# Moving GpSimd's gram mask ahead of the last residual addition and the FP6 product

## The diff under test

In GpSimd's loop body the mask of the four gram parts moves up, to stand directly behind the gating. Behind it come the product with the FP6 scales, then the last residual addition (these two change places), then what followed the mask before. The scalars of the last norm, lnf, move up as well, from behind the gating to ahead of the division by the FP6 scales. No operation is added, removed or changed in size; the drain and the other engines' programs are as they were.

```diff
                 if tail:
                     for n in halves:
                         invert_o_norm(g2, n)
+                if finish:
+                    for n in halves:
+                        make_rstd("lnf", g4, n)
                 if end or weight_half:
                     for n in halves:
                         divide_by_scale(pool, g3, n)
@@
                         scale_o(pool, g2, n)
                     for n in halves:
                         gate_o(pool, g2, n)
-                if finish:
+                if front:
+                    for q in range(Q4):
+                        mask_gram(g0, q)
+                if end or weight_half:
                     for n in halves:
-                        make_rstd("lnf", g4, n)
+                        times_scale(pool, g3, n)
                 if finish:
                     for n in halves:
                         add_x1(pool, g4, n)
-                if end or weight_half:
-                    for n in halves:
-                        times_scale(pool, g3, n)
                 if front:
-                    for q in range(Q4):
-                        mask_gram(g0, q)
                     if ahead:
                         for n in halves:
                             make_rstd("ln1", back(g0, -1), n)
```

## The program it belongs to

```python
# x: (8, 2048, 512); 16 heads of 32
def attn(x):                      # gated delta rule
    q = l2norm(silu(conv4(x @ Wq))) / sqrt(32)
    k = l2norm(silu(conv4(x @ Wk)))
    v = silu(conv4(x @ Wv))
    gate, beta = x @ Wg, sigmoid(x @ Wb)
    for t in tokens:
        err = (v_t - k_t . S) * beta_t
        S = S + outer(k_t, err)
        o_t = q_t . S
    o = o * rsqrt(mean(o * o) + 1e-5) * nw * silu(gate)
    return o @ Wo

def ffn(x):                       # blocks of 32 rounded to FP6 (E2M3) with a scale each
    return dequant(quant(x)) @ dequant(quant(weight)).T + bias

x = x + layernorm(attn(layernorm(x)))
x = x + layernorm(ffn(layernorm(x)))
```

## Where the time went without the edit

| what | before |
|---|---|
| median of 3 runs | 750.45 us (750.31 to 751.25) |
| the profiled execution's own time | 751.83 us |
| its span, slowest core (core 0) | 750.0 us |
| the other cores' spans | 740.4 to 746.3 us |
| VectorE busy | 588.2 us (78%) |
| TensorE busy | 581.5 us (78%) |
| GpSimd busy | 358.0 us (48%) |
| ScalarE busy | 301.2 us (40%) |
| chain that ended last | DVE 46%, PE 24%, issue 12%, POOL 11%, ACT 5% |

### Its profile

The page is one execution under the profiler, slowest core; times in us unless marked ns, Lnnn a source line. Parts: engine busy times, 40 slices in busy tenths (PEclk is TensorE's granted clock), DMA queues, the critical chain, the costliest instruction groups (busy, mean ns, idle before and its releaser), DMA issues.

```text
span 750.0 us, 32897 instructions; the slowest of 8 cores (740.4 to 750.0 us)
## 1 busy us (share of the span) xinstructions
PE 581.5 (78%) x14459; PEld 400.7 (53%) x14459; DVE 588.2 (78%) x1294; ACT 301.2 (40%) x741; POOL 358.0 (48%) x467
## 2 busy tenths in 40 slices
PE   1469349969996899889968996989698978589455
PEld 0345227657764775467536753676467644465122
DVE  2677995798889889998799888979797859833673
ACT  2356205433534372436333732464335533323232
POOL 3023431442563567355755676456755574522342
PEclk9978667856888899999979998999899998669786
DMA  6500000010001000000200001000100010001001
GB/s 196 185 1 2 29 0 3 32 59 4 3 3 59 3 4 5 30 4 4 59 30 3 5 33 56 3 4 5 57 3 4 3 58 4 3 3 60 29 28 56
DMA packets 10461, 21.29 MB, mean 28 GB/s; under 512 B 976, under 2 KB 976, under 8 KB 10320
## 3 DMA queue, kind: packets, MB, share of 16 engines
q1 hardware_dynamic: 10320, 19.20, 7.9%
HBM read 15.01 MB, written 4.19 MB: 26 GB/s over the span
## 4 chain that ended last, share of the span: by engine, by line
DVE 46%; PE 24%; issue 12%; POOL 11%; ACT 5%; DMA 1%; POOLq 0%; SPq 0%; DVEq 0%; ACTq 0%
DVE inv L1090 12%; DVE outer L1086 11%; DVE acc L999 7%; PE bank L496 4%; PE bank L497 3%; PE bank L498 3%; PE bank L607 2%; PE chain_ps L543 2%; DVE inv L1070 2%; PE bank L531 2%; PE bank L589 2%; DVE inv_t L1096 2%; POOL neg_b_gram L1350 1%; DVE w_part L951 1%; POOL v_tok L356 1%
## 5 line engine op out<-in xcount | busy, mean ns | idle before, releaser
L999 DVE SCALAR_TENSOR_TENSOR acc<-raw,params,acc 128x256 f32<-128x256 f32 x288 | 146.1, 562 | 19.3 <-ACT acc L708 19.3
L1090 DVE TENSOR_TENSOR inv<-inv,outer 128x30 f32<-128x30 f32 (+14 forms) x240 | 103.5, 431 | 7.6
L1086 DVE TENSOR_TENSOR outer<-inv 128x30 f32<-128x30 f32 (+14 forms) x240 | 88.6, 369 | 6.8
L607 PE MATMUL bank<-w_f,late_rows 128*128 128x512 f32 x128 | 72.0, 698 | 9.4 <-ACT gate L733 8.9
L589 PE MATMUL bank<-w_o,o_gated 128*128 128x512 f32 x128 | 65.2, 636 | 10.4 <-issue 10.4
L743 ACT ACTIVATE u_sb<-chain_ps 128x128 f32<-128x128 f32 x64 | 17.9, 280 | 120.3 <-PE chain_ps L543 120.1
L531 PE MATMUL bank<-kq 32*32 32x64 f32 x2048 | 57.8, 226 | 7.4 <-issue 7.3
L1364 POOL TENSOR_TENSOR o_rstd<-o_var,minus_half 128x16 f32<-128x16 f32 x16 | 48.3, 3033 | 28.4 <-DVE o_var L1112 28.4
L739 ACT ACTIVATE rhs<-chain_ps 128x128 f32<-128x128 f32 x64 | 17.8, 279 | 93.3 <-PE chain_ps L543 93.2
L531 PEld LDWEIGHTS bank<-kq 32*32 32x32 f32 x2048 | 36.4, 107 | 31.8 <-issue 31.3
L543 PE MATMUL chain_ps<-rhs,inv_t 32*32 32x32 f32 x2048 | 32.0, 202 | 25.4 <-DVE inv_t L1101 20.1
(11 more groups left out here) (178 smaller groups left out, 1660.6 us busy)
## 6 DMA issues: line engine op xcount, KB each, us to landing
x_in<-in_x_dram SPq DMA_DIRECT2D x8, 512.0 KB, 3.9
late_rows<-in_x_dram SPq DMA_DIRECT2D x7, 512.0 KB, 4.8
out_dram<-late_rows SPq DMA_DIRECT2D x12, 256.0 KB, 2.2
late_rows<-in_L_attn_Wk_dram SPq DMA_DIRECT2D x4, 256.0 KB, 5.6
late_rows<-in_L_attn_Wq_dram SPq DMA_DIRECT2D x4, 256.0 KB, 7.7
late_rows<-in_L_attn_Wv_dram SPq DMA_DIRECT2D x4, 256.0 KB, 8.4
late_rows<-in_L_attn_Wg_dram SPq DMA_DIRECT2D x4, 256.0 KB, 8.7
z_q<-in_L_ffn_weight_dram SPq DMA_DIRECT2D x2, 512.0 KB, 6.6
```

The source lines that it names most:

```text
L607: last = pe.matmul(b[:], x_dt[:, kc, P * n:P * n + P], w_f[:, kc], start=(kc == 0), stop=(kc == Q4 - 1))
L999: dve.scalar_tensor_tensor(a[:, m], r[:, m, j:j + G], conv_w[:, t, 2 * half + m, j:j + 1], a[:, m], ALU.mult, ALU.add).then_inc(conv_made. ...
L1086: dve.tensor_tensor(o, inv[:, j + 1:, j:j + 1].broadcast_to([P, n, j]), inv[:, j:j + 1, 0:j].broadcast_to([P, n, j]), ALU.mult).then_inc(s ...
L1090: dve.tensor_tensor(inv[:, j + 1:, 0:j], inv[:, j + 1:, 0:j], o, ALU.add).then_inc(s.sem, 1)
```

## Timing with the edit

New time over old: 0.9711, so faster.

| what | after |
|---|---|
| median of 4 runs | 727.03 us (726.37 to 730.29) |
| before, 4 runs alongside | 750.38 us (745.81 to 751.25) |
| ratio to before | 0.9711, 95% interval 0.9688 to 0.9735 |
| the profiled execution's own time, its span | 730.29 us, 728.5 us (core 6) |
| the other cores' spans | 721.3 to 725.8 us |

The change takes 23.35 us off the medians, and 21.7 us by the ratio (750.38 x 0.0289). The forecast was 15.

What follows compares the result with a forecast made beforehand. VectorE was taken to set the pace where the change acts: 21.2 us of mask waits less 4 x 1 for stretched steps, less about 2 for TensorE, gives 15 us off 750.45, or 735.5 us, range 729 to 743.

Steps and rivals of the forecast that it cites:

- The wait goes entirely: VectorE ahead of the transpose into `inv`: its 4.73 us wait for GpSimd's last mask vanishes; 21.2 us in four waits.
- The sum for those bodies: Late bodies with a mask wait: 21.2 us less 4 x 1 is 17, less about 2 for TensorE, 15 us saved.
- 1 us a body: VectorE in the late bodies: three masks and the FP6 product beside its busy steps cost about 1 us each body.
- the 2 us for TensorE: Late bodies: about 2 us of the saving is lost where TensorE, not VectorE, sets the pace.
- this cost: VectorE's convolution steps beside GpSimd's products: four took 3.95 us where six took 2.46; a step lost 0.6 us.
- The strongest way to the other side: GpSimd's moved work stretches VectorE's convolution and elimination steps beyond 4.73 us, shifting the wait: about 753 us; chance of slower 0.06.
- The lnf scalars in the idle time ahead of the division: GpSimd's loop body: the last norm's scalars run in the 5.33 us it stands idle before dividing by the FP6 scales.

## Review

### Why the prediction was wrong, and what it had right

The forecast was 735.5 us, 15 us off, in a range of 729 to 743; measured were 727.03 us against 750.38, a ratio of 0.9711 (0.9688 to 0.9735). The direction was right and the size was not.

**The main cause.** The gain has two sources. VectorE no longer waits for GpSimd's mask in the last four bodies: with the new order in those bodies alone the kernel took 732.28 us against 747.85, a gain of 15.6 us. And GpSimd's masks no longer run back to back with the FP6 product beside VectorE's convolution steps in bodies 1 to 3: with the new order in those three alone it took 743.14 us, a gain of 4.7 us. The forecast had the first and not the second.

**The wait goes entirely: right.** The prediction counted 21.2 us in four waits for the mask, from the list of waits. After the change that line is gone on every core, and the last mask ends 2.0 us (body 7) to 3.2 us (bodies 4 to 6) before the transpose that needs it.

**The sum for those bodies: right, in part by luck.** It took off 1 us a body for steps stretched beside the masks and the product, and 2 us in all where TensorE sets the pace. As the mean of the eight cores in the profiled executions, VectorE was busy 4.0 us longer in bodies 4 to 7. The convolution steps took 3.7 us more and the FP6 roundings 2.1 us more, while the small scaling of the queries' squared norms into `q_term` took 1.4 us less and the transposes into `inv` 0.4 us less. The prediction named neither the roundings nor what was given back, and these nearly cancel. No row stood behind the 2 us for TensorE; 2.2 us did come back as other waits, nearly all for the tap of each convolution that ScalarE makes. Some 1.5 us of it are new waits, most of them in body 5, ahead of which ScalarE had itself stood idle for 2.4 us until TensorE's recurrence delivered; behind the rest, in body 4, no wait for TensorE shows. So 21.6 us of waits less 4.0 and less 2.2 is the 15.4 us by which these bodies shortened.

**The step that failed: the sum stopped at the four bodies with a wait.** It left out bodies 1 to 3, where the change also turns product and mask around, because VectorE waited for no mask there. But a list of waits shows only idle time. In these bodies GpSimd's product and three masks formed one run of 4.95 us (140.48 to 145.43 in body 1 of core 2), beside it the six convolution steps took 5.46 us, and VectorE was busy all the while. After the change the same six took 2.45 us in body 1 and, on most cores, 3.40 in bodies 2 and 3. Less 0.43 to 0.53 us for stretched roundings, that is 2.6, 1.5 and 1.5 us, or 5.6 us, against 5.7 us that the three bodies lost as the mean of the cores and 4.7 us measured with them alone. The prediction had named this cost, from a row in which four steps took 3.95 us beside products, but only as one that the change adds. Where the old order had more of it, the change takes it away. With these 5 us the sum would have been about 730.5 us, inside the range; the rest of the miss is taken up below.

**The strongest way to the other side** was that stretched steps would eat up the saved wait, or that the wait would only move to another place. Of about 5.4 us a body, 1.0 went to a busier VectorE and 0.5 to other waits, so both happened and both were small. With the product put back ahead of the mask the stretch was at its worst, 5.45 us for the six steps in every body from 1 to 7, and still the kernel took 734.12 us. That gave back 7.5 us by the ratios and 5.8 us in the lengths of the bodies, 4.3 of them in bodies 1 to 3. In bodies 4 to 6 VectorE's shorter waits for ScalarE and its shorter roundings made up for it.

**The lnf scalars in the idle time ahead of the division: right, and of no use.** They fit there, but with them left behind the gating the kernel took 727.91 us, a ratio of 0.973 (0.97 to 0.9759). The masks then came 4 us later, and only in body 7 did VectorE wait for them, 0.67 us. They no longer stretched the convolution steps and roundings, but the scaling into `q_term` and, with the additions, the first step of the elimination lost 0.5 and 1.0 us a body.

**What is left.** The two parts make 20.3 us, and the medians of the whole differ by 23.35. The time of a run is that of its slowest core, and in the profiled execution before, core 0 ran TensorE at a granted clock of 0.65 from 78 to 112 us and 0.76 from 112 to 150 (1 is the full 2.4 GHz), where core 2 had 0.70 and 0.90, and it needed 2.3 and 2.5 us more for bodies 1 and 2. After, core 6 shows the like (0.62 and 0.76, and 2.7 and 1.2 us more), in the slowest of the four runs, 730.29 us. In the other three no core's mean granted clock was below 0.898, and they took 726.37 to 727.23 us. The runs of before beside the experiments had a median of 747.85 us, 2.5 us less than those beside the change. Whether such cores were commoner in the runs of before than in those of the change stays open, as beside the change the cores' clocks are known for only one execution of the kernel before; I claim no more than the 20 us for the order.

### What to carry to other kernels

When work moves within one engine's program, look for the gain in every stage that the move touches, not only in those where another engine is seen waiting: here some 5 of 20 us came from such stages. Compare the length of one and the same group of instructions where it runs alone and where it runs beside the moved work: a neighbour that slows a busy engine stands in no list of waits. In this kernel GpSimd's large operations cost VectorE nothing where VectorE waited, scaled the gram out of PSUM (0.38 to 0.43 us) or transposed the keys (1.23 to 1.25 us beside them as well as alone), and a long idle time of GpSimd ahead of a burst (here 7.12 us) showed where there was room.

### What the runs showed of the hardware

The price of a neighbour on GpSimd depends on what VectorE is doing. Convolution steps, with two tensors in SBUF as inputs, took 0.41 us each alone (2.46 for six) and 0.91 us each beside five large GpSimd operations, two of the FP6 product and three masks (5.46 for six): 3.0 us lost to five, 0.6 each. The scaling of the gram out of PSUM took 0.38 to 0.43 us beside GpSimd's large operations as well as alone. The Trainium skill's page "SBUF — State Buffer", in "Who interferes with whom", says that a VectorE instruction with two SBUF inputs contends with a GpSimd instruction that reads SBUF, while one with at most one SBUF tensor input, outside its two-port modes, does not. By the steps and the gram the trace agrees. The same section lists `tensor_scalar` among what can enter a two-port mode and then contend; the pair of roundings, a TENSOR_SCALAR, took 0.75 us alone (body 1 before), 1.38 where the gating ran beside the first, and 1.91 where masks ran beside them, which agrees.

With the product put back ahead of the mask, VectorE's steps took 2.0 us more in each of bodies 4 to 6, as the mean of the eight cores, and the bodies were no longer for it: VectorE's idle time shrank by 1.3 us, the roundings by 0.5 and the scaling into `q_term` by 0.3.
